# Counting graph edges by (source place) x (sorted key of target and source tile) straight into the adjacency matrix, with the first layer's normalised rows made on ScalarE

## The edit

Each edge gets a key, ten times its target plus the number of its source's tile, and a place, its source within that tile. Keys grow with the targets, so a chunk's keys lie in a window of 416 that moves on by about 74 per chunk. VectorE makes a one-hot row of 128 places and one of 416 keys per chunk, and one or two matmuls add their product to blocks of 500 keys (50 targets by 10 source tiles) that rotate through four PSUM banks. ScalarE copies each of the 25 finished blocks to its columns of `CSR`. The 206 steps become 170, a node tile is taken every 8.5 steps, and the transposes of the counts go. The degrees come out of the first head instead, as two further columns of ones beside its products (132 columns for 130). The normalised rows of the first layer move from VectorE to ScalarE, with a scale and a bias that GpSimd makes in four operations on one column (one operation before). The test for edges outside the windows, which chooses between the quick and the general way, becomes one on the keys.

```diff
+PERIOD = EC // NT
+CSTEP = 74
+WK = 416
+LEFT = 172
+BD = 50
+BK = BD * NT
+NBK = N // BD
+KRING = 4
+ROUND = 1.5 * 2.0 ** 23
...
+def first_key(c):
+
+    return N * (c // PERIOD) + CSTEP * (c % PERIOD) - LEFT
+
+
+def key_pieces(c):
+
+    lo, hi = max(0, first_key(c)), min(NBK * BK, first_key(c) + WK)
+    return [(b, max(lo, b * BK), min(hi, (b + 1) * BK)) for b in range(lo // BK, (hi - 1) // BK + 1)]
...
+        n_const = 5
+        FIRST = [min(c for c in range(EC) if any(x[0] == b for x in key_pieces(c))) for b in range(NBK)]
+        LAST = [max(c for c in range(EC) if any(x[0] == b for x in key_pieces(c))) for b in range(NBK)]
+        SLOT_START = [(17 * k) // 2 for k in range(NT + 2)]
...
                 pool.wait_ge(s_const, 3)
+
+                def first_deviation_of(t):
+
+                    answered[0] += 1
+                    pool.wait_ge(s_rq, answered[0])
+                    x, low_x = rstd[:, t:t + 1], low_mean_first[:, t:t + 1]
+                    nc.gpsimd.tensor_scalar(x, mv[:, t:t + 1, 1], EPS, None, ALU.add).then_inc(s_dev, 1)
+                    nc.gpsimd.tensor_scalar(low_x, mv[:, t:t + 1, 0], -1.0, None, ALU.mult).then_inc(s_dev, 1)
+                    pool.wait_ge(s_dev, 3 * t + 2)
+                    nc.gpsimd.tensor_tensor(x, x, minus_half[:, 0:1], ALU.pow).then_inc(s_dev, 1)
+                    pool.wait_ge(s_dev, 3 * t + 3)
+                    nc.gpsimd.tensor_tensor(shift_first[:, t:t + 1], low_x, x, ALU.mult).then_inc(s_ra, 1)
...
-                    answer_inverse_sqrt(pool, rstd[:, t:t + 1])
+                    first_deviation_of(t)
...
+                pool.wait_ge(s_out, 1)
+                pool.wait_ge(s_v, 1)
+                nc.gpsimd.memset(X_rows[:, 0, :, 6 * DP:6 * ROOM].bitcast(F32), 1.0).then_inc(s_one, 1)
...
+                def count(c):
+
+                    pe.wait_ge(s_oh, c + 1)
+                    for b, lo, hi in key_pieces(c):
+                        if c == FIRST[b] and b >= KRING:
+                            pe.wait_ge(s_blk, b - KRING + 1)
+                        ins = nc.tensor.matmul(pc[:, b % KRING, lo - b * BK:hi - b * BK], ohw[:, c % RING, :],
+                                               ohk[:, c % RING, lo - first_key(c):hi - first_key(c)],
+                                               start=c == FIRST[b], stop=c == LAST[b], skip_group_check=True)
                     ins.then_inc(s_ohf, 1)
...
+                for n in range(EC):
                     k, at = slot_of(n)
...
-                        if at == 5:
+                        if at == 4:
                             project(k - 1, 0)
-                    if n == STEP_OF[SINGLE, FIRST[SINGLE]]:
+                    if n == 96:
...
-                        turn_counts(t - 1, TURN[c])
-                    if n == 180:
+                    if n == 150:
                         pe.wait_ge(s_dif, 1)
                         spread = pe.value_load(flag[0:1, 0:1], min_val=0, max_val=1)
                         pe.sem_inc(s_mf, NT)
...
+                    count(n)
+                pe.wait_ge(s_ar, 3)
...
+                        plain_end = 4 * DP + 2 * first
                         pe.wait_ge(s_xn, h + 1)
                         for g, (d0, d1) in enumerate(GROUPS):
                             bank = (g + buf) % 2
                             pe.wait_ge(s_ev, JOBS * h + g + 1)
+                            if first and g == 0:
+                                pe.wait_ge(s_blk, blocks_before(d1))
+                                pe.wait_ge(s_one, 1)
...
                                     if s:
-                                        nc.tensor.matmul(O[0:P, bank, d - d0, 2 * DP:4 * DP], CSR[:, s, d * P:(d + 1) * P],
-                                                         X[:, buf, s, 4:6, :].rearrange("p k d -> p (k d)"),
-                                                         start=False, stop=False)
+                                        nc.tensor.matmul(O[0:P, bank, d - d0, 2 * DP:plain_end], CSR[:, s, d * P:(d + 1) * P],
+                                                         X_rows[:, buf, s, 4 * DP:2 * DP + plain_end],
+                                                         start=False, stop=False, skip_group_check=first)
                                     ins = nc.tensor.matmul(O[0:P, bank, d - d0, 0:4 * DP], kept,
                                                            X[:, buf, s, 0:4, :].rearrange("p k d -> p (k d)"),
-                                                           start=s == 0, stop=s == NT - 1)
+                                                           start=s == 0, stop=s == NT - 1, skip_group_check=first)
...
+                def z_of(i):
+
+                    act.wait_ge(s_ra, i + 1)
+                    if i >= 2:
+                        act.wait_ge(s_zt, 2 * (i - 1))
+                    nc.scalar.activation(Z[:, i % 2, :], XR[:, i, :], ACT.Identity, bias=shift_first[:, i:i + 1],
+                                         scale=rstd[:, i:i + 1]).then_inc(s_z, 1)
...
+                def copy_block(b):
+
+                    act.wait_ge(s_ohf, LAST[b] + 1)
+                    nc.scalar.copy(CSR[:, :, b * BD:(b + 1) * BD],
+                                   pc[0:P, b % KRING, 0:BK].rearrange("p (n s) -> p s n", s=NT)).then_inc(s_blk, 1)
...
-                        if at == 5:
+                        if at == 4:
                             take(k - 1, 0)
-                    if n == 132:
+                    if at == 7 and node_tile(k) is not None:
+                        z_of(k)
...
+                    for b in range(NBK):
+                        if n == LAST[b] + 1:
+                            copy_block(b)
+                    if 0 <= n - 119 < NT:
+                        products_of(0, n - 119)
...
-                    if n == 195:
+                    if n == 146:
                         negated(act, 0, 0)
...
+                        if degrees:
+                            nc.scalar.copy(deg[:, d0:d1], O[0:P, bank, 0:d1 - d0, 4 * DP])
...
+                ch(nc.vector.tensor_scalar(tile_f, pct[0:P, 0:EC], float(P // 2), 1.0 / P, ALU.subtract, ALU.mult),
+                   nc.vector.tensor_copy(srcf[:, :], pct[0:P, 0:EC]),
+                   nc.vector.tensor_copy(dstf[:, :], pct[0:P, EC:2 * EC]))
+                ch(nc.vector.tensor_scalar(tile_f, tile_f, ROUND, None, ALU.add),
+                   nc.vector.scalar_tensor_tensor(keyf[:, :], dstf[:, :], float(NT), startf, ALU.mult, ALU.subtract))
+                ch(nc.vector.tensor_scalar(tile_f, tile_f, ROUND, None, ALU.subtract))
+                ch(nc.vector.tensor_tensor(keyf[:, :], keyf[:, :], tile_f, ALU.add),
+                   nc.vector.scalar_tensor_tensor(within_f[:, :], tile_f, -float(P), srcf[:, :], ALU.mult, ALU.add))
...
-                    ch(nc.vector.bn_aggr(mv[:, i, :], stats[:, i, :]))
-                    ch(nc.vector.tensor_scalar(rstd[:, i:i + 1], mv[:, i:i + 1, 1], EPS, None, ALU.add))
-                    asked_at[i] = ask_inverse_sqrt(dve)
...
-                def z_of(i):
-
-                    dve.wait_ge(s_ra, asked_at[i])
-                    if i >= 2:
-                        dve.wait_ge(s_zt, 2 * (i - 1))
-                    nc.vector.tensor_scalar(Z[:, i % 2, :], XR[:, i, :], mv[:, i, 0:1], rstd[:, i:i + 1],
-                                            ALU.subtract, ALU.mult).then_inc(s_z, 1)
...
+                    asked[0] += 1
+                    nc.vector.bn_aggr(mv[:, i, :], stats[:, i, :]).then_inc(s_rq, 1)
+
+                def onehots(c):
+
+                    if c >= RING:
+                        dve.wait_ge(s_ohf, c - RING + 1)
+                    nc.vector.tensor_scalar(ohw[:, c % RING, :], iota[:, 0:128], within_f[:, c:c + 1], None, ALU.is_equal)
+                    nc.vector.tensor_scalar(ohk[:, c % RING, :], iota[:, 0:WK], keyf[:, c:c + 1], None,
+                                            ALU.is_equal).then_inc(s_oh, 1)
...
+                for n in range(EC):
                     k, at = slot_of(n)
-                    onehots(t, c)
+                    onehots(n)
                     if node_tile(k) is not None:
+                        if at == 4:
+                            prepare(k)
                         if at == 6:
-                            prepare(k)
-                        if at == 8:
                             scale(k)
-                        if at == 9:
-                            z_of(k)
-                    if n == 115:
+                    if n == 82:
                         outside_windows()
-                    if n == 131:
+                    if n == 99:
                         extremes()
-                    if n == 142:
+                    if n == 104:
                         bounds_on_diagonal()
-                    if n == 153:
+                    if n == 113:
                         differences()
-                    if n == 185:
+                    if n == 138:
```

(139 more changed lines are left out.)

67 lines of the change are left out of this document (13 added, 54 removed).

## What the kernel has to compute

```python
def _layernorm(x, axis=-1, eps=1e-05):
    m = jnp.mean(x, axis=axis, keepdims=True)
    v = jnp.var(x, axis=axis, keepdims=True)
    return (x - m) / jnp.sqrt(v + eps)

# N = 1250 nodes, 21250 edges (src, dst), sorted by dst; x is 1250 x 768
def _L0_gnn_ref(h, src, dst, W, attn_l, attn_r, W_res):      # 12 heads of 64
    n = h.shape[0]
    hv = h.reshape(n, H, DIN)
    ft = jnp.einsum('nhd,od->nho', hv, W)
    a1 = jnp.sum(ft * attn_l, axis=-1)
    a2 = jnp.sum(ft * attn_r, axis=-1)
    e = jax.nn.leaky_relu(a1[src] + a2[dst], negative_slope=NEG_SLOPE)
    m = jax.ops.segment_max(e, dst, num_segments=n)
    m = jnp.where(jnp.isfinite(m), m, 0.0)
    w = jnp.exp(e - m[dst])
    denom = jax.ops.segment_sum(w, dst, num_segments=n)
    alpha = w / jnp.maximum(denom[dst], 1e-16)
    msg = alpha[:, :, None] * ft[src]
    agg = jax.ops.segment_sum(msg, dst, num_segments=n)
    res = jnp.einsum('nhd,od->nho', hv, W_res)
    out = jax.nn.relu((agg + res).reshape(n, H * DOUT))
    return out
...
    edge_index = jnp.stack([src, dst])
    x = x + _L0_gnn_ref(_layernorm(x, axis=-1), src, dst, L0_gnn_W, L0_gnn_attn_l, L0_gnn_attn_r, L0_gnn_W_res)
    x = x + _L0_ffn_ref(_layernorm(x, axis=-1)[None], L0_ffn_Wg, L0_ffn_bg, L0_ffn_W1, L0_ffn_b1, L0_ffn_W2, L0_ffn_b2)[0]
    x = x + _L1_gnn_ref(_layernorm(x, axis=-1), L1_gnn_W1, L1_gnn_b1, L1_gnn_W2, L1_gnn_b2, edge_index)
    x = x + _L1_ffn_ref(_layernorm(x, axis=-1)[None], L1_ffn_w_fc, L1_ffn_b_fc, L1_ffn_w_proj, L1_ffn_b_proj, L1_ffn_alpha_e, L1_ffn_alpha_r)[0]
    return x
```

## The kernel as it stood

| | us |
|---|---|
| median of 3 runs | 999.81 |
| lowest, highest run | 998.71, 1001.49 |
| span of the profiled execution (no time of its own beside it) | 998.0 |
| TensorE busy | 978.0 (98%) |
| VectorE busy | 597.3 (60%) |
| ScalarE busy | 312.3 (31%) |
| GpSimd busy | 67.5 (7%) |

### Profiler output for the unedited kernel

One profiled execution on the slowest core, in us unless ns is written; L12 is line 12 of the kernel. 1 busy time (PEld: TensorE's weight loads), 2 busy tenths in 40 slices (PEclk: granted clock), 3 DMA queues, 4 the chain that ended last, 5 costly groups with the idle time before them and its releaser, 6 DMA issues.

```text
span 998.0 us, 15944 instructions
## 1 busy us (share of the span) xinstructions
PE 978.0 (98%) x5726; PEld 792.6 (79%) x5726; DVE 597.3 (60%) x1280; ACT 312.3 (31%) x890; POOL 67.5 (7%) x135
## 2 busy tenths in 40 slices
PE   8999999999999999999899999999999999999998
PEld 6777678999999999986566666666998557988895
DVE  8987899999999999996233238551111111432422
ACT  3444354655565566444101112221111111101101
POOL 2100000000000000123122210000000000000000
PEclk9999999999999999999999999999999999999999
DMA  6000010111111111008582439114001003411002
GB/s 164 2 1 1 1 57 18 36 39 39 43 45 46 48 45 38 14 22 293 167 324 96 152 148 302 56 51 147 1 1 47 1 1 89 113 32 31 16 16 64
DMA packets 40172, 70.00 MB, mean 70 GB/s; under 512 B 21103, under 2 KB 25205, under 8 KB 39602
## 3 DMA queue, kind: packets, MB, share of 16 engines
q1 hardware_dynamic: 37423, 58.81, 18.7%
q0 software_dynamic: 2080, 10.23, 3.0%
q10 hardware_dynamic: 611, 0.20, 0.1%
HBM read 50.10 MB, written 19.12 MB: 69 GB/s over the span
## 4 chain that ended last, share of the span: by engine, by line
PE 89%; DVE 7%; issue 1%; ACT 1%; DMA 1%; POOL 0%; DVEq 0%; SPq 0%; POOLq 0%
PE O L983 19%; PE pw L1161 16%; PE pw L1225 7%; PE pa L1190 7%; PE pc L851 7%; PE O L980 7%; PE ph L1076 5%; PE py L1100 5%; PE pw L1254 4%; PE pa L1237 4%; PE pf L816 2%; DVE ohs_a L1645 2%; PE pt L1149 1%; PE pf L851 1%; DVE ohd L1642 1%
## 5 line engine op out<-in xcount | busy, mean ns | idle before, releaser
L983 PE MATMUL O<-X,masks 125*125 125x260 f32 x1200 | 276.6, 329 | 0.0
L980 PE MATMUL O<-X,CSR 125*125 125x130 f32 x1080 | 244.6, 227 | 0.0
L983 PEld LDWEIGHTS O<-X,masks 125*125 125x125 f32 x1200 | 221.3, 187 | 0.1
L1838 DVE SCALAR_TENSOR_TENSOR masks<-a2b,NA,CSR 125x375 fp32r<-125x375 f32 (+1 forms) x360 | 211.6, 650 | 5.6 <-PE O L983 4.3
L980 PEld LDWEIGHTS O<-X,CSR 125*125 125x125 f32 x1080 | 203.6, 189 | 0.0
L2103 DVE SCALAR_TENSOR_TENSOR UL<-pw,dinv,UH 125x768 fp32r<-125x768 f32 x20 | 20.4, 1018 | 107.7 <-ACT UH L1564 107.7
L1161 PE MATMUL pw<-W 128*125 128x384 f32 x240 | 79.1, 486 | 0.8 <-ACT W L1557 0.8
L851 PE MATMUL pc<-ohs_a,ohd 125*125 125x512 f16 x375 | 77.4, 345 | 0.8 <-DVE ohs_a L1645 0.8
L1161 PE MATMUL pw<-region,xr_or_h 128*125 128x384 f32 x240 | 77.6, 486 | 0.0
L1161 PEld LDWEIGHTS pw<-region,xr_or_h 128*125 128x125 f32 x240 | 45.0, 188 | 32.1
L1645 DVE TENSOR_SCALAR ohs_a<-iota,srcf 125x1250 f16<-125x1250 f16 x128 | 69.6, 544 | 0.0
(11 more groups left out here) (259 smaller groups left out, 1434.4 us busy)
## 6 DMA issues: line engine op xcount, KB each, us to landing
a2b<-a_rows SPq DMA_DIRECT2D x12, 610.4 KB
W<-in_L_ffn_W SPq DMA_DIRECT2D x4, 1152.0 KB, 6.5
WM<-in_L_ffn_W SPq DMA_DIRECT2D x4, 1152.0 KB, 10.2
xr_or_h<-in_x SPq DMA_DIRECT2D x10, 336.0 KB
XH<-in_x SPq DMA_DIRECT2D x12, 280.0 KB
z_rows<-region SPq DMA_DIRECT2D x10, 336.0 KB
region<-y_rows SPq DMA_DIRECT2D x10, 336.0 KB
x_rows<-xr_or_h SPq DMA_DIRECT2D x10, 336.0 KB
```

Of the source, the lines that this page charges most:

```text
L980: nc.tensor.matmul(O[0:P, bank, d - d0, 2 * DP:4 * DP], CSR[:, s, d * P:(d + 1) * P], X[:, buf, s, 4:6, :].rearrange("p k d -> p (k d)"), ...
L983: ins = nc.tensor.matmul(O[0:P, bank, d - d0, 0:4 * DP], kept, X[:, buf, s, 0:4, :].rearrange("p k d -> p (k d)"), start=s == 0, stop=s == ...
L1838: nc.vector.scalar_tensor_tensor(masks[:, s, 0:(d1 - d0) * P], a2b[:, buf, d0 * P:d1 * P], NA1[:, s, bass.ds(h, 1)], CSR[:, s, d0 * P:d1 * ...
```

## A guess before measuring

Node tiles were taken as bound by the TensorE-ScalarE chain: ten tiles to 78 us, then 29 and about 6, so heads near 114 instead of 164.6. With 1 us off the first head, 999.8 becomes 949 us, range 937 to 964.

## On the chip

Faster: a run takes 4.6% less time than it did.

The changed kernel takes 954.86 us (median of 4 runs, 952.71 to 955.84) against 999.91 us before on the same chip: a ratio of 0.9541, 95% interval 0.9524 to 0.9558. The profiled execution took 954.02 us, with a span of 952.3 us.

What follows compares the result with a forecast made beforehand.

Steps and rivals of the forecast that it cites:

- a new step: Counting on VectorE: 416 columns cost 0.24 us and 128 cost 0.16 by a straight line, so 0.40 us.
- the step that missed: Node tiles: bound by the chain between TensorE and ScalarE, about 6.3 us a tile with some wait for block copies.
- the two counting steps: Node-tile chain: two steps counted together with the copy of the turned rest, 0.6 us for both.
- The term that was mis-sized: Node-tile chain: projecting a half on TensorE, put at 1.33 us, twice a tile.
- copying the turned rows and turning the rest: Node-tile chain, between the first copy out and the counts: put at 0.9 us.
- the second copy, without the counts: Node-tile chain: copying the turned rest, put at 0.6 us together with counting two steps.
- the term that was left out: Start of the node tiles: first rows at about 15 us, then ten tiles to 78, with no extra first-tile time.
- what lies behind the tiles: Between node tiles and heads: 71 steps at 0.40 take 29 us; extremes, bounds, differences, low parts and waits about 6.
- From the start of the heads on: First head: turning the last counts inside it goes, 1 us; the later stages stay.
- The rows on ScalarE and GpSimd: Node tiles: ScalarE's rows fit beside the projection; GpSimd's longer sequence is hidden, VectorE running up to eight chunks ahead.
- The lower clock, the way in which it might have become slower: Whole stage and first head: idle TensorE drops to its lower clock, giving 1010 us; slower had chance 0.03.

## Looking back

### Why the prediction held, and which terms were too small

The main cause of the 45 us is the smaller count: 170 steps of 416 columns on TensorE and 128 + 416 on VectorE in place of 206 steps of 1250 columns and 125 + 1250. The heads begin at 120.20 us instead of 164.58, and this shift is 44.4 of the 45.7 us between the two spans.

- **Beside the node tiles (24.0 us of it, from the start of the last projection, 108.09 to 84.05): TensorE's columns and steps.** Before, TensorE was full there (69.3 of 70 us busy from 30 to 100), and a tile took 9.47 us for 10.5 steps. Now a tile takes 6.77 us for 8.5 steps. With each count done three times in the steps beside the tiles, 1248 columns a step, TensorE was full again, the tile took 8.31 us and the kernel 967.82 us: the heads began 12.6 us later, so about 13 of the 24 us came back in 71 steps. The other 11 go with fewer steps for a tile and with the transposes of the counts that are gone, neither of which was run by itself. The window of the kernel before (stretch, its length, busy us of PE, PEld, DVE, ACT and POOL, granted TensorE clock, DMA share, GB/s):

```profile
30.00:100.00 70.00, 69.29 (x406) 51.56 (x403) 58.35 (x182) 30.77 (x91) 5.36 (x7) 1.00 0.00 1
```

- **Behind the node tiles (20.3 us of it): VectorE's comparisons.** The prediction put a new step at 0.40 us, from a straight line through the times for 125 and 1250 columns, and the trace shows 0.40. Before, the two engines held this part in turn: its chain of waits runs through TensorE's counts from 118 to 130 us, through VectorE's comparisons, 0.62 us a step, for most of 130 to 153, and through TensorE's counts again up to the heads (lines below). One more comparison of 0.16 us in each of these 71 steps moved the heads from 120.20 to 132.31 us, and to 131.16 when two matmuls of no use were added to each step from 104 on as well; in the 71 steps beside the tiles it changed nothing (953.68 us). So VectorE holds one half of the stage and has room in the other. How the 20.3 us divide between the shorter step and the fewer steps was not run. The Trainium skill, VectorE: DVE Perf Modes, section Mode 4×_2P — both tricks at once, has an operation with one source tensor move packed 16-bit values at 4 elements a cycle, and its Specifications give 0.96 GHz; the estimate from that page is 0.075 us for 288 more columns. The trace agrees: keys take 0.24 us and places 0.16.

```profile
124.98 3.73 PE pc L851 x21
...
146.43 0.46 DVE ohs_a L1645
147.05 0.46 DVE ohs_a L1645
...
161.08 3.74 PE pf L851 x21
```

- **What holds the tiles now (the step that missed): named rightly, 0.47 us too short.** The prediction expected a chain of two projections, two copies out and the turn of the rows, 6.3 us a tile; it is that chain, at 6.77, without the two counting steps that the prediction had in it. Leaving ScalarE's two copies of the residual rows (0.38 us each) out of each tile shortened it to 6.00 us and the kernel to 947.81 us. The term that was mis-sized is the projection: 1.33 us was read where TensorE passed from work to work, so that its start lay under other matmuls. Here TensorE waits before it, and it adds 1.59. Two of them are 0.52 us a tile, about what the forecast of a tile was short by. Two smaller misses nearly cancel: copying the turned rows and turning the rest took 1.05 us where 0.9 was put (66.36 to 67.41), and the second copy, without the counts, 0.42 where 0.6 was put.
- **The first tile (the term that was left out).** The prediction counted ten tiles from the first tile's rows, at about 15 us, and had the last tile done at 78. The rows were ready at 14.69, but the last tile's copies ended near 86.7, 8.7 us later than said: 4.7 of it is 0.47 in each of ten tiles, and about 3 the first tile alone. From the first turn of its rows to its second projection it took 8.41 us (14.74 to 23.15), a later tile 5.35 (65.17 to 70.52), in part because TensorE's matmuls ran at half their later pace there: those of the first projection took 2.98 us. About 1 us is not accounted for.
- **How near the sum came is in part luck.** For what lies behind the tiles the prediction added up 35 us, and it took 33.5, which gives back part of the 8.7. So the heads began at 120.20 us instead of 114, and the kernel took 954.86 us instead of 949. From the start of the heads on it was 1.3 us shorter than before, where 1 us was expected.
- **The rows on ScalarE and GpSimd: neutral for each tile, as said, but not hidden ahead of the first.** With them back on VectorE the tile took the same 6.77 us and the kernel 952.18 us against 954.86, a difference within the intervals of the two ratios. In that trace the first tile's rows were ready at 13.33 us instead of 14.69, and the heads began 1.35 us earlier: ahead of the first tile GpSimd's longer sequence and ScalarE's longer operation (1.03 us for VectorE's 0.68) are in the chain, which the prediction had called hidden.
- **The lower clock, the way in which it might have become slower: half there.** The granted clock did fall in the late steps, to 0.64 from 96 to 100 us and 0.65 from 108 to 112, but VectorE, busy for all of both stretches, held these steps, and the clock was back at 1.00 when the heads began. The margin is thin: with 0.16 us more on VectorE in each late step the profiled execution's clock went to 0.50 and stayed there up to 172 us, and the kernel took 972 us and more, where 966 was due. With two matmuls of no use added to each step from 104 on it took 965.40 us.

### What to carry to other kernels

When two engines are both full, cutting the work of both can expose a third limit: here, beside the node tiles, the hand-offs between TensorE and ScalarE around one PSUM buffer, which the rows already showed, piece by piece, before the change. Read a piece's duration from a place where the engine stands as it will stand afterwards: the projection that added 1.33 us to the chain on a full engine added 1.59 on one that had waited. And before work is taken from TensorE ahead of a dense stage, see what its granted clock will be when that stage begins.

### What the runs showed of the hardware that was not expected

TensorE's clock stayed down in a dense stage. With one more comparison on VectorE in each late step, the granted clock of the profiled execution fell to 0.50 (the 1.2 GHz level) from about 98 us on, behind a stretch in which TensorE waited in the counting steps (busy for 4.45 of the 8 us from 92 to 100), and it was still 0.50 from 130 to 172 us, in which TensorE was busy for 41.44 of 42 us with the heads; from 176 us on it was 1.00. In the changed kernel, whose steps have 0.16 us less of VectorE's work, it was at 1.00 from 112 us on, before the heads began. The Trainium skill, TensorE: Matmul & The Clock Gate, section What's actually happening, says that "the default state is throttled, and activity releases the throttle". The 0.50 of the sparse steps and the 1.00 of the heads behind the filled ones (two added matmuls a step) agree with it. The 42 us of heads at 0.50 do not: a busy engine alone does not tell at which level it runs. Why the clock stayed down for so long is open.

The granted clock also did not tell everything: in the changed kernel the six matmuls of the first projection took 2.98 us, against 1.58 in later tiles, and the four transposes at 14.74 us took 1.09 against 0.59 to 0.63, while the recorded clock of these stretches reads 1.00. The gap of 1.92 us in which TensorE stood idle just ahead of those transposes is not the cause by itself: with the rows put back on VectorE that gap was 0.37 us, and the first projection took 2.97 us all the same. In the kernel before, where TensorE was busy for all of 8 to 12 us, four such transposes took 0.59 us at 14.47. What decides it was not tried.
